# Score columns beside the value columns in two attention projections: two matmuls of 272 (or 264) columns per step in place of one of 512 and one of 32 (or 16)

### What is the reference?

```python
h = relu(layernorm(x))                          # 2048 x 512
seq = (h @ W).reshape(N, H, DH)                 # values; H = 16 in layer 0, 8 in layer 3
score1 = einsum('nhd,d->hn', seq, a1)           # one number per row and head
score2 = einsum('nhd,d->hn', seq, a2)
attn = softmax(mask(leaky_relu(score1[:, :, None] + score2[:, None, :])))
hidden = einsum('hij,jhd->ihd', attn, seq)      # and x = x + what follows from hidden
```

### Which lines change?

The weight tile becomes two halves of 256 value columns, each followed by `heads` score columns: `w[:, k, s, 0:272]` in layer 0 and `w[:, k, s, 0:264]` in layer 3. `project` makes two matmuls per k, one per half, each into a bank of its own, and the separate score matmuls go, except for the first tile of layer 0, where the folded weights come later than the rest. The load of W is two transfers, and `head_weights` and the copies out of PSUM use the new layout. The tile `wa` and the PSUM tiles `ps_s` go; `ps_v` is two banks per buffer.

```diff
-def head_weights(nc, dve, w, a12, wa, terms, heads, wa_step, wa_ready):
+def head_weights(nc, dve, w, a12, terms, heads, wa_step, wa_ready):
+    HALF = D // 2
     for s in range(2):
         if s:
             dve.wait_ge(wa_ready, s)
-        nc.vector.tensor_tensor(terms, w, a12[:, s:s + 1, :].broadcast_to([P, KT, D]), ALU.mult).then_inc(wa_step, 1)
+        nc.vector.tensor_tensor(terms.rearrange("p k (s n) -> p k s n", s=2), w[:, :, :, 0:HALF],
+                                a12[:, s:s + 1, :].rearrange("p o (s n) -> p o s n", s=2)
+                                .broadcast_to([P, KT, 2, HALF]), ALU.mult).then_inc(wa_step, 1)
         dve.wait_ge(wa_step, s + 1)
-        nc.vector.tensor_reduce(wa[:, :, s * heads:(s + 1) * heads],
-                                terms.rearrange("p k (h d) -> p k h d", h=heads), AX_X, ALU.add).then_inc(wa_ready, 1)
+        nc.vector.tensor_reduce(w[:, :, s, HALF:HALF + heads], terms.rearrange("p k (h d) -> p k h d", h=heads), AX_X,
+                                ALU.add).then_inc(wa_ready, 1)
 
 def load_head_weights(sp, w, w_dram, a12, a12_dram, w_loaded):
-    sp.dma_start(w, w_dram.rearrange("(k p) n -> p k n", p=P)).then_inc(w_loaded, 16)
+    for s in range(2):
+        half = slice(s * D // 2, (s + 1) * D // 2)
+        sp.dma_start(w[:, :, s, 0:D // 2], w_dram[:, half].rearrange("(k p) n -> p k n", p=P)).then_inc(w_loaded, 16)
     sp.dma_start(a12, a12_dram.unsqueeze(0).broadcast_to([P, 2, D])).then_inc(w_loaded, 16)
...
-        ps_v = [m.ps(f"ps_v{p}", [P, D]) for p in range(2)]
-        ps_s = [m.ps(f"ps_s{p}", [P, 512]) for p in range(2)]
+        HALF = D // 2
+        ps_v = [m.ps(f"ps_v{p}", [P, 2, 512]) for p in range(2)]
...
                 def out(t, pair, par):
                     dve.wait_ge(projected, t + 1)
-                    nc.vector.tensor_copy(values[:, t, :, 0:dh],
-                                          ps_v[par][:].rearrange("p (h d) -> p h d", h=heads))
+                    nc.vector.tensor_copy(values[:, t, :, 0:dh].rearrange("p (s h) d -> p s h d", s=2),
+                                          ps_v[par][:, :, 0:HALF].rearrange("p s (h d) -> p s h d", d=dh))
                     if later(t):
                         dve.wait_ge(rows_turned, t - 1)
-                    nc.vector.tensor_copy(s12_tile[par][:], ps_s[par][:, 0:2 * heads]).then_inc(tile_scores, 1)
-                    nc.vector.tensor_copy(s12[:, t, :], ps_s[par][:, 0:2 * heads]).then_inc(values_out, 1)
+                    scores = ps_v[par][:, :, HALF:HALF + heads]
+                    nc.vector.tensor_copy(s12_tile[par][:].rearrange("p (s h) -> p s h", s=2),
+                                          scores).then_inc(tile_scores, 1)
+                    nc.vector.tensor_copy(s12[:, t, :].rearrange("p (s h) -> p s h", s=2),
+                                          scores).then_inc(values_out, 1)
...
                 def project(t, pair, par):
...
+                    first = x_src is not None and isinstance(t, int) and t == 0
+                    width = HALF if first else HALF + heads
                     for k in range(KT):
-                        nc.tensor.matmul(ps_v[par][:], ht[par][:, k, :], w[:, k, :],
-                                         start=(k == 0), stop=(k == KT - 1))
-                    if x_src is not None and isinstance(t, int) and t == 0:
+                        for s in range(2):
+                            mm = nc.tensor.matmul(ps_v[par][:, s, 0:width], ht[par][:, k, :], w[:, k, s, 0:width],
+                                                  start=(k == 0), stop=(k == KT - 1))
+                    if first:
                         pe.wait_ge(wa_ready, 2)
-                    for k in range(KT):
-                        mm = nc.tensor.matmul(ps_s[par][:, 0:2 * heads], ht[par][:, k, :], wa[:, k, :],
-                                              start=(k == 0), stop=(k == KT - 1))
+                        for s in range(2):
+                            for k in range(KT):
+                                mm = nc.tensor.matmul(ps_v[par][:, s, HALF:HALF + heads], ht[par][:, k, :],
+                                                      w[:, k, s, HALF:HALF + heads],
+                                                      start=(k == 0), stop=(k == KT - 1))
                     mm.then_inc(projected, 1)
```

More of the change, by code:

```diff
@@ L250, in build_projection @@
     dh = D // heads
-    w, a12, wa = weights
+    w, a12 = weights
     with ExitStack() as stack:
@@ L307, in start_adj_loads @@
                     if isinstance(t, int) and t == 1:
-                        pool.wait_ge(w_loaded, 32)
+                        pool.wait_ge(w_loaded, 48)
                         adj_loads(pool)
@@ L375, in out @@
                     dve.wait_ge(projected, t + 1)
-                    nc.vector.tensor_copy(values[:, t, :, 0:dh],
-                                          ps_v[par][:].rearrange("p (h d) -> p h d", h=heads))
+                    nc.vector.tensor_copy(values[:, t, :, 0:dh].rearrange("p (s h) d -> p s h d", s=2),
+                                          ps_v[par][:, :, 0:HALF].rearrange("p s (h d) -> p s h d", d=dh))
                     if later(t):
                         dve.wait_ge(rows_turned, t - 1)
-                    nc.vector.tensor_copy(s12_tile[par][:], ps_s[par][:, 0:2 * heads]).then_inc(tile_scores, 1)
-                    nc.vector.tensor_copy(s12[:, t, :], ps_s[par][:, 0:2 * heads]).then_inc(values_out, 1)
+                    scores = ps_v[par][:, :, HALF:HALF + heads]
[3 more added lines that the diff above has]
+                                          scores).then_inc(values_out, 1)
                 def weights_by_head(t, pair, par):
                     if x_src is not None and isinstance(t, int) and t == 0:
-                        dve.wait_ge(w_loaded, 32)
-                        head_weights(nc, dve, w, a12, wa, wa_terms, heads, wa_step, wa_ready)
+                        dve.wait_ge(w_loaded, 48)
+                        head_weights(nc, dve, w, a12, wa_terms, heads, wa_step, wa_ready)
                 dve.sem_inc(values_out, 2)
@@ L429, in project @@
                     if x_src is not None and isinstance(t, int) and t == 0:
-                        pe.wait_ge(w_loaded, 32)
+                        pe.wait_ge(w_loaded, 48)
                     pe.wait_ge(ht_ready, t + 1)
                     pe.wait_ge(values_out, t + 1)
+                    first = x_src is not None and isinstance(t, int) and t == 0
+                    width = HALF if first else HALF + heads
                     for k in range(KT):
-                        nc.tensor.matmul(ps_v[par][:], ht[par][:, k, :], w[:, k, :],
-                                         start=(k == 0), stop=(k == KT - 1))
-                    if x_src is not None and isinstance(t, int) and t == 0:
+                        for s in range(2):
+                            mm = nc.tensor.matmul(ps_v[par][:, s, 0:width], ht[par][:, k, :], w[:, k, s, 0:width],
+                                                  start=(k == 0), stop=(k == KT - 1))
+                    if first:
                         pe.wait_ge(wa_ready, 2)
-                    for k in range(KT):
-                        mm = nc.tensor.matmul(ps_s[par][:, 0:2 * heads], ht[par][:, k, :], wa[:, k, :],
-                                              start=(k == 0), stop=(k == KT - 1))
+                        for s in range(2):
[3 more added lines that the diff above has]
+                                                      start=(k == 0), stop=(k == KT - 1))
                     mm.then_inc(projected, 1)
@@ L1687, in build @@
                 p = Mem(nc, proj, "proj0w")
-                weights = (p.sb("w", [P, KT, D])[:], p.sb("a12", [P, 2, D])[:], p.sb("wa", [P, KT, 32])[:])
+                weights = (p.sb("w", [P, KT, 2, D // 2 + 16])[:], p.sb("a12", [P, 2, D])[:])
                 done_with = build_projection(nc, "proj0", consts, x_tiles(1), (a["x"], a["w0"], a["a0"]), weights,
@@ L1706, in build @@
                 p = Mem(nc, proj, "proj3w")
-                weights = (p.sb("w", [P, KT, D])[:], p.sb("a12", [P, 2, D])[:], p.sb("wa", [P, KT, 16])[:])
+                weights = (p.sb("w", [P, KT, 2, D // 2 + 8])[:], p.sb("a12", [P, 2, D])[:])
                 build_second_product(nc, x2, x3, x_tiles(0), adj8, z_parts, shared, stats, weights,
```

### What did one profiled run look like?

The page is one execution under the profiler, slowest core; times in us unless marked ns, Lnnn a source line. Parts: engine busy times, 40 slices in busy tenths (PEclk is TensorE's granted clock), DMA queues, the critical chain, the costliest instruction groups (busy, mean ns, idle before and its releaser), DMA issues. The chain is left out here.

```text
span 1655.0 us, 36714 instructions
## 1 busy us (share of the span) xinstructions
PE 1462.0 (88%) x15478; PEld 1108.1 (67%) x15478; DVE 1055.3 (64%) x1491; ACT 882.6 (53%) x913; POOL 253.3 (15%) x330
## 2 busy tenths in 40 slices
PE   6975799999997967999479989989389999999698
PEld 3535799999997423444134434446389999999586
DVE  4356999999992774556522232233588888887473
ACT  2218999999991660111321100022698888885053
POOL 3620000000000341333210000068100000000033
PEclk9997899999998988999789989999699999999799
DMA  8502110111101324444400022200100000000223
GB/s 165 77 7 77 53 46 36 54 53 54 53 3 47 96 95 160 152 144 139 150 0 0 1 89 76 71 7 0 42 27 27 14 27 27 27 27 2 64 77 102
DMA packets 35616, 97.97 MB, mean 59 GB/s; under 512 B 3936, under 2 KB 4832, under 8 KB 31328
## 3 DMA queue, kind: packets, MB, share of 16 engines
q1 hardware_dynamic: 29776, 70.66, 13.2%
q0 software_dynamic: 5696, 25.17, 6.2%
HBM read 91.23 MB, written 17.17 MB: 65 GB/s over the span
## 5 line engine op out<-in xcount | busy, mean ns | idle before, releaser
L778 PE MATMUL att_ps_sums<-att_parts,all_ring 128*128 128x132 f16 (+1 forms) x6144 | 725.1, 231 | 57.4 <-DVE att_parts L689 20.7
L601 ACT ACTIVATE all_ring<-att_s_wide,keep_step_bias 128x1024 fp8e4<-128x1024 f32 (+1 forms) x432 | 605.6, 1497 | 64.0 <-DMA att_s_wide<-s_rows 38.4
L778 PEld LDWEIGHTS att_ps_sums<-att_parts,all_ring 128*128 128x128 fp8e4 x6144 | 566.8, 98 | 60.1 <-issue 51.5
L785 PE MATMUL att_ps_sums<-att_minus,all_adj 128*128 128x66 f16 x4096 | 367.1, 194 | 0.0
L785 PEld LDWEIGHTS att_ps_sums<-att_minus,all_adj 128*128 128x128 fp8e4 x4096 | 363.6, 99 | 0.0
L785 PE MATMUL att_ps_sums<-att_parts,all_ring 128*128 128x195 bf16 x2048 | 357.5, 249 | 0.0
L666 DVE TENSOR_TENSOR all_ring<-all_ring,all_adj 128x2048 int32<-128x2048 int32 (+1 forms) x128 | 224.5, 1754 | 66.2 <-ACT all_ring L601 65.0
L785 PEld LDWEIGHTS att_ps_sums<-att_parts,all_ring 128*128 128x128 fp8e4 x2048 | 200.3, 98 | 0.3
L1090 PE MATMUL norm_prod_hi<-all_ring,all_values_or_sym 128*128 128x512 f16 x256 | 98.7, 386 | 34.1 <-PEq L1278 34.1
L1090 PE MATMUL lin_prod_hi<-all_ring,all_adj 128*128 128x512 f16 x256 | 97.9, 382 | 20.9 <-DMA lin_bias<-in_b 20.9
L1090 PE MATMUL second_prod_hi<-all_ring,all_adj 128*128 128x512 f16 x256 | 99.5, 389 | 8.1 <-PEq L1342 4.1
(11 more groups left out here) (167 smaller groups left out, 1924.6 us busy)
## 6 DMA issues: line engine op xcount, KB each, us to landing
att_s_wide<-s_rows SPq DMA_DIRECT2D x16, 1024.0 KB, 5.0
lin_adj_rows<-in_adj POOLq DMA_DIRECT2D x16, 1024.0 KB, 5.2
att_s_wide<-s_rows SPq DMA_DIRECT2D x16, 512.0 KB, 3.7
all_ring<-in_x SPq DMA_DIRECT2D x16, 256.0 KB, 7.3
all_adj<-in_adj_t POOLq DMA_DIRECT2D x4, 1024.0 KB, 32.8
out_x<-in_x SPq DMA_DIRECT2D x16, 256.0 KB, 2.8
after_l<-out_x SPq DMA_DIRECT2D x16, 256.0 KB, 2.8
lin_x<-after_l SPq DMA_DIRECT2D x16, 256.0 KB, 2.8
```

What stands on the lines that cost most here:

```text
L601: op = nc.scalar.activation(mask[g % 2][:, j, :].bitcast(F8), s1_wide[g % 2][:], ACT.Relu, bias=step_bias[:, j, g // NU:g // NU + 1], scal ...
L778: nc.tensor.matmul(out[:, 0:width], mask[p][:, j, near].bitcast(F8), parts[u][:, j, 0:width], start=(opens_bank and q == 0), stop=(j == T ...
L785: mm = nc.tensor.matmul(out[:, side:2 * side], rest_of, b_terms, start=False, stop=(j == T - 1), skip_group_check=True)
```

### What were the times without the change?

| what | before |
|---|---|
| median time | 1658.04 us |
| the profiled execution's own time / its span | 1656.67 us / 1655.0 us |
| TensorE busy (matmuls), whole span | 1462.0 us, 88% |
| TensorE busy, 60 to 96 us (layer 0's projection) | 36.00 of 36.00 us, granted clock 1.00 |
| TensorE busy, 1126 to 1160 us (layer 3's projection) | 34.00 of 34.00 us, granted clock 1.00 |
| GpSimd busy, 60 to 96 us | 22.52 of 36.00 us |
| GpSimd busy, 1126 to 1160 us | 30.50 of 34.00 us |
| first value matmul of layer 0 / of layer 3 starts at | 11.6 us / 1084.8 us |
| last score matmul of layer 0 / of layer 3 starts at | 97.5 us / 1161.3 us |
| what TensorE and VectorE waited for at 11.6 us | the load of a12, issued last of the weights |

### What was expected?

TensorE was taken to bound both projections, with GpSimd limiting layer 3 after the change. Layer 0's 9 us less 0.7 us and layer 3's 2 to 2.5 us made about 11 us: 1647 us, range 1641 to 1654 us.

### Faster or slower?

Faster: a run takes 0.86% less time than it did.

| what | before | after |
|---|---|---|
| median time | 1658.04 us (5 runs, 1654.68 to 1659.80) | 1644.27 us (5 runs, 1640.59 to 1645.32) |
| ratio after to before | | 0.9914, 95% interval 0.9895 to 0.9932 |
| span of the profiled execution | 1655.0 us | 1639.8 us |
| layer 0: first value matmul to the first matmul of the next stage | 93.03 us (11.64 to 104.67) | 85.30 us (11.26 to 96.56) |
| layer 3: first normalised tile to the first attention matmul | 105.58 us (1081.89 to 1187.47) | 102.35 us (1072.37 to 1174.72) |

The kernel is faster by 13.8 us, 0.9%. In the two profiled executions, whose spans differ by 15.2 us, the two projections give 7.7 us and 3.2 us.

A forecast was written before the change was run, and what follows sets the result against it.

The forecast's parts named there:

- TensorE's own sum: Layer 0's step after the change: 16 records x 0.228 us + 0.58 us of transposes = 4.22 us, 0.61 us less.
- just does: Layer 0: turned tile in SBUF 4.53 us after the projection two tiles earlier; TensorE wants it after 4.80 us.
- The later start: Layer 0: the load of a12 stands behind one more transfer, delaying the start and costing perhaps 0.7 us.
- the limit: Layer 3: GpSimd, nearly full, no faster than about 4.7 us a tile, so only 2 to 2.5 us gained.
- the prediction's sum: Both projections: layer 0's 9 us less 0.7 us, plus layer 3's 2 to 2.5 us, together about 11 us.
- Its way to no gain: Both projections: sixteen unhidden weight loads, 0.26 us a slot, step near 4.8 us, 1658 us; within 0.2% had chance 0.09.
- Its middle way: The loop of VectorE, GpSimd and ScalarE sets a 4.5 us step, about 1652 us; no chance of its own.

### Why was the prediction right?

**The main cause.** The kernel is 13.8 us faster because TensorE, which set the step of both projections, no longer runs the narrow score matmuls. Each of their records cost about 0.1 us however few its columns: 0.102 us with 32 columns, 0.107 us with 16. The wider matmuls take the same score columns in for what those columns cost, 0.229 us a record of 272 columns against 0.43 us for 512. With the old matmuls put back into the new layout the time was 1657.52 us against 1657.53 us for the kernel before; with twice as many narrow matmuls it was 1682.85 us. So nothing of the gain that can be measured comes from the banks, the layout or the order of the loads.

A narrow record's price is most likely that of its weight load. The Trainium skill, page "TensorE: Matmul & The Clock Gate", section "LDWEIGHTS (loading the stationary operand)", puts a load at its columns divided by 1.2, in nanoseconds, which is 107 ns for 128 columns; the trace agrees, with 0.102 to 0.107 us a narrow record. Its section "Back-to-back issue gap" says that the spacing of matmuls is set by load and matmul together, pipelined; the trace agrees there too, as at 256 columns the record takes 0.216 us, in proportion to its columns, with its load hidden.

That the load sets this price is argued, as no run changed the stationary columns of a score matmul. Two views of the kernel before speak for it. A float32 load of 32 stationary columns shows as 0.10 us and one of 128 as 0.19 us, so a load takes longer with more stationary columns. And 0.1 us is not what any record costs at the least: sixteen bf16 records of one moving column, each with 128 stationary columns, take 0.55 us together, though here the type differs too.

```profile
64.67 0.10 PEld L447 LDWEIGHTS proj_ps_r<-all_ident,proj_s_tile 128*32 128x32 f32 x1
...
65.32 0.19 PEld L434 LDWEIGHTS proj_ps_v<-proj0w_w,proj_ht 128*128 128x128 f32 x1 [0.24 <-issue]
...
121.87 0.55 PE L489 MATMUL lonely_ps_col<-all_over_p,all_lonely_wide 128*128 128x1 bf16 x16 [0.79 <-DVE all_lonely_wide L499]
```

**Layer 0: mechanism right, size a little too large.** The prediction had the step fall from 4.83 to 4.22 us, and put the layer's gain at 9 us less 0.7 us. The step fell to 4.32 us on average (4.37 and 4.27 in turn), and the stretch from the first value matmul to the next stage from 93.03 to 85.30 us, 7.7 us. TensorE's own sum was right: with VectorE's copies moved one step later in its order, every step took 4.21 or 4.22 us. What failed was the check that the rest of the loop "just does" keep up. It compared when the turned tile is in SBUF with when the projection wants it, and found 0.27 us to spare. The tighter meeting lies earlier: TensorE wants the normalised tile for the turn itself, and ScalarE ended that at 68.57 us, 0.05 us before the turn started at 68.62. That costs 0.1 us a step. The profile before showed how close this was:

```profile
67.71 0.81 ACT L186 ACTIVATE proj_h<-all_ring,proj_ln_shift,proj_ln_rstd 128x512 f32 x1 [3.30 <-POOL proj_ln_shift L180]
```

This tile was normalised at 68.52 us and turned at 69.13 us; a turn 4.22 us behind the one at 64.31 us would have wanted it at 68.53 us, so 0.01 us was to spare.

In the traces the twelve steps from the fourth tile's turn to the last one's give 6.2 us of the layer's 7.7 us (57.92 to 51.68 us), and the wait kept back another 1.1 us. The end of the layer gives 1.2 us, and the step ahead of the twelve, at a granted clock of 0.71 before and 0.65 after, only 0.3 us (6.58 to 6.28 us). The first tile of layer 0 keeps its score matmuls apart and now has twice as many records for them, 3.13 us instead of 1.92 us. This cost the layer no time: the turn behind them hangs on ScalarE's normalised tile and came 12.30 us behind the first value matmul in both kernels.

**The later start did not come.** The prediction took off 0.7 us because the load of a12, which the start waits for, now stands behind one more transfer. Its issue did move from 3.61 to 4.17 us, but the first value matmul started at 11.26 us after the change and at 11.64 us before it; in the other five executions traced it started between 11.57 and 11.98 us with the new loads, and at 12.01 us with the old ones.

**Layer 3: the limit was named rightly, its price was a little high.** The prediction said that GpSimd could go no faster than about 4.7 us a tile, so that this layer would gain only 2 to 2.5 us. It gained 3.2 us. GpSimd's step was 4.35 to 4.37 us in the first three steps of the loop, 4.91 us in the fourth, and then 4.63 us on average (4.59 and 4.67), which is the 4.62 us (1120.81 to 1125.43) that the prediction had read off and rounded up. From the fourth step on GpSimd sits idle for 0.18 to 0.50 us ahead of its squaring, which it did not in the first three; what ends that idle time the profile does not name. The 13 steps give 3.5 us and the end of the layer 0.5 us; 0.7 us were lost ahead of the steps, from the first turn to the third tile's, which took 7.54 us at a granted clock of 0.60 against 6.80 us at 0.77. That GpSimd is the limit is shown: with its running sum of the values left out, the changed kernel took 1636.19 us, 8 us less, and the step of this layer fell to 4.2 us; the same edit took only 1.3 us off the kernel before, whose step stayed 4.83 us. Without the sum the change is therefore worth 20 us by the medians (1656.24 to 1636.19), with it 13.8 us; about 1 us of that difference goes with the granted clock ahead of the steps (0.71 without the sum, 0.60 with it).

**The total.** The two layers give 11.0 us in the traces, against 10.3 to 10.8 us in the prediction's sum, which it rounded to 11 us. That the sum came so near is in part luck, as its misses have opposite signs: layer 0 gave 0.6 us less than predicted, layer 3 some 1 us more. The remaining 4.2 us of the 15.2 us between the two spans lie in stages that the change does not touch (1456.4 to 1452.2 us). Over the seven executions traced these stages took 1455.1 to 1457.0 us in the four with narrow score records, and 1452.2, 1452.8 and 1455.7 us in the three with the wide matmuls. The matrix product that starts at 838.0 us before and at 830.8 us after, for one, took 117.5 us at a granted clock of 0.98 before and 116.0 us at 0.99 after, up to the start of the next. Whether this is chance or goes with the change was not tested.

**The other ways it named.** Its way to no gain was that sixteen full-size weight loads do not hide behind shorter matmuls, at 0.26 us a slot. The records take 0.229 us at 272 columns and 0.216 us at 256, in proportion to the 0.43 us of 512, so the loads do hide. Its middle way, a loop of VectorE, GpSimd and ScalarE that sets 4.5 us, came true in kind in layer 0, but at 4.3 us.

### What carries over to other kernels?

Here a float32 record with 32 moving columns or fewer cost 0.10 to 0.11 us, however few they were, so two products with the same stationary operand belong side by side in one moving operand, even if a full-width matmul has to be cut in two for it; the halves of 256 columns and more still cost only their columns. Price such a change by the step of the loop, and before that list what the other engines need per step: here the freed 0.7 us of TensorE in layer 3 ran into GpSimd after 0.2 us. Check each meeting point of the loop, the earliest one first, since the one with the most room says nothing about the others.

### What was not expected of the hardware?

TensorE's matmul row stays full where it waits: from 60 to 85 us after the change it is busy 25.00 of 25.00 us, though turns came up to 0.15 us late in that stretch (4.37 us from the one before, against 4.22 us where nothing was waited for). The windows after the change (us and instructions of each engine, granted clock, share and rate of DMA):

```profile
60.00:85.00 25.00, 25.00 (x123) 20.50 (x124) 10.46 (x38) 8.47 (x19) 18.45 (x24) 1.00 0.07 7
1100.00:1135.00 35.00, 32.60 (x158) 25.73 (x156) 13.05 (x51) 10.64 (x22) 32.06 (x39) 1.00 0.00 0
```

Only in layer 3, where the wait per step is longer, does the busy time fall below the stretch (32.60 of 35.00 us), while GpSimd fills 32.06 of it. The small waits show in the distances between turns and in the releaser of the weight load, not in the busy time.
